# A graph network on one core: in the first layer, five plain float32 tiles (1, 4, 7, 10, 13) in place of four (2, 6, 10, 14)

## The edit

In the first layer of each graph the plain tiles are 1, 4, 7, 10 and 13; in the second and third they remain 2, 6, 10 and 14. The count of split units per graph goes from 72 to 70, and with it the place in the ring of buffers that each later split unit takes. The other lines carry the choice per layer into the waits.

```diff
@@ -80,9 +80,10 @@
 
 
 
-NATIVE = (2, 6, 10, 14)
-SPLIT_TILES = [t for t in range(T) if t not in NATIVE]
-SPLIT_UNIT = [t not in NATIVE for _, t, _ in UNITS]
+
+NATIVE = ((1, 4, 7, 10, 13), (2, 6, 10, 14), (2, 6, 10, 14))
+SPLIT_TILES = [(layer, t) for layer in range(L) for t in range(T) if t not in NATIVE[layer]]
+SPLIT_UNIT = [t not in NATIVE[layer] for layer, t, _ in UNITS]
 SPLIT_PER_GRAPH = sum(SPLIT_UNIT)
 
 
@@ -143,7 +144,7 @@
 
 def split_tiles(layer, t):
 
-    return layer * len(SPLIT_TILES) + sum(1 for s in SPLIT_TILES if s <= t)
+    return sum(1 for s in SPLIT_TILES if s <= (layer, t))
 
 
 def count(u, chosen):
@@ -460,7 +461,7 @@
             elif layer > 0:
                 act.wait_ge(s_h, CHUNKS * b + (layer - 1) * G + t // TG + 1)
                 act.wait_ge(s_unit, NU * b + last_unit(layer - 1, t) + 1)
-            xs = xs_full if t in NATIVE else xs_hi
+            xs = xs_full if t in NATIVE[layer] else xs_hi
             nc.scalar.activation(xs[:, t], feat[:, t], ACT.Copy, scale=dinv[:, t:t + 1]).then_inc(s_xhi, 1)
 
         def wait_buffer(eng, b, end, u):
@@ -661,7 +662,7 @@
                 nc.vector.tensor_tensor(newton[:], newton[:], root[:], ALU.mult).then_inc(s_newton, 1)
 
         def split_x_lo(dve, b, layer, t):
-            if t in NATIVE:
+            if t in NATIVE[layer]:
                 return
             dve.wait_ge(s_xhi, L * T * b + layer * T + t + 1)
             nc.vector.scalar_tensor_tensor(out=xs_lo[:, t], in0=feat[:, t], scalar=dinv[:, t:t + 1],
@@ -862,17 +863,17 @@
 
         def gather_unit(pe, b, end, u):
             layer, t, h = UNITS[u]
-            if h == 0 and t in NATIVE:
+            if h == 0 and t in NATIVE[layer]:
                 pe.wait_ge(s_xhi, L * T * b + layer * T + t + 1)
             elif h == 0:
-                pe.wait_ge(s_xlo, L * len(SPLIT_TILES) * b + split_tiles(layer, t))
+                pe.wait_ge(s_xlo, len(SPLIT_TILES) * b + split_tiles(layer, t))
             if t == 0 and layer > 0:
                 pe.wait_ge(s_zsb, CHUNKS * b + (layer - 1) * G + 2 * h + 2)
             elif t == 0 and end:
                 pe.wait_ge(s_rel_act, 2 * b - 1 + h)
                 pe.wait_ge(s_rel_dve, 2 * b - 1 + h)
             pair = (2 * h, 2 * h + 1)
-            if t in NATIVE:
+            if t in NATIVE[layer]:
                 if layer == 0:
                     pe.wait_ge(s_turned, NV * b + PER_J * (t // TG) + PER_J)
                 for g in pair:
@@ -1009,7 +1010,7 @@
                 if u in BIAS_AT:
                     g = BIAS_AT.index(u)
                     pool.wait_ge(s_xhi, L * T * b + (L - 1) * T + (g + 1) * TG)
-                    pool.wait_ge(s_xlo, L * len(SPLIT_TILES) * b + split_tiles(L - 1, (g + 1) * TG - 1))
+                    pool.wait_ge(s_xlo, len(SPLIT_TILES) * b + split_tiles(L - 1, (g + 1) * TG - 1))
                     h = feat[:, g * TG:(g + 1) * TG]
                     nc.gpsimd.tensor_tensor(h, h, bias[:, L - 1:L].broadcast_to([P, TG, P]), ALU.add).then_inc(s_hb, 1)
```

## What the kernel has to compute

```python
def _L0_gnn_ref(x, adj, W1, b1, W2, b2, W3, b3):
    deg = jnp.sum(adj, axis=-1)
    dinv = jnp.power(deg + EPS, -0.5)
    adj_norm = dinv[:, :, None] * adj * dinv[:, None, :]
    # _gcn(h, W, b, act) = act((adj_norm @ h) @ W + b)
    h = _gcn(x, adj_norm, W1, b1, relu) + x
    h = _gcn(h, adj_norm, W2, b2, relu) + h
    h = _gcn(h, adj_norm, W3, b3, None) + h
    return h

def _L1_gnn_ref(x, adj, W_w, W_b, A, gate_w, gate_b):
    h = x @ W_w.T + W_b
    e = (h @ A) @ h.T
    e = e + e.T
    attention = softmax(where(adj > 0, e, NEG), axis=1) * adj
    h_prime = relu(attention @ h)
    coeff = concatenate([x, h_prime], axis=-1) @ gate_w + gate_b
    return coeff * x + (1.0 - coeff) * h_prime
```

## Baseline

| | |
|---|---|
| median of three runs | 2299.15 us |
| profiled execution, its own time / span | 2301.39 us / 2299.6 us |
| granted TensorE clock, mean | 0.995 of full |
| busy: TensorE, VectorE, ScalarE, GpSimd | 2157.7, 1837.7, 1610.5, 591.2 us |
| L682 VectorE `a_lo`, x576 | 697.9 us, mean 1233 ns |
| L479 ScalarE `a_hi`, x512 | 533.4 us, mean 1053 ns |
| L629 VectorE transpose, x224 | 269.1 us, mean 1227 ns |
| L879 TensorE plain product, x768 | 354.0 us, mean 592 ns |
| L886, L888, L890 TensorE split products, x1152 each | 423.5, 359.4, 356.3 us |
| idle before L886 until VectorE's `a_lo` was there | 17.2 us |

### One profiled run, no edit

The page is one execution under the profiler, slowest core; times in us unless marked ns, Lnnn a source line. Parts: engine busy times, 40 slices in busy tenths (PEclk is TensorE's granted clock), DMA queues, the critical chain, the costliest instruction groups (busy, mean ns, idle before and its releaser), DMA issues.

```text
span 2299.6 us, 26173 instructions
## 1 busy us (share of the span) xinstructions
PE 2157.7 (94%) x8328; PEld 1460.1 (63%) x8328; DVE 1837.7 (80%) x2743; ACT 1610.5 (70%) x2511; POOL 591.2 (26%) x217
## 2 busy tenths in 40 slices
PE   0699999999999999999999999999999999999997
PEld 0477656766577665776657766677656766577754
DVE  5777879878898778986798868987779878898754
ACT  3687775878758677686767867587775877755474
POOL 0001460016500263012620127001470015500164
PEclk9999999999999999999999999999999999999999
DMA  9243475435845277453755429453475435730001
GB/s 261 87 147 124 113 168 145 160 124 134 177 127 176 102 157 162 138 174 95 165 143 160 160 73 197 117 190 124 106 168 145 162 129 129 172 83 0 33 17 43
DMA packets 357721, 303.83 MB, mean 132 GB/s; under 512 B 25680, under 2 KB 316624, under 8 KB 357584
## 3 DMA queue, kind: packets, MB, share of 16 engines
q1 hardware_dynamic: 334608, 285.37, 46.3%
q10 hardware_dynamic: 22976, 16.79, 3.0%
HBM read 276.89 MB, written 25.17 MB: 131 GB/s over the span
## 4 chain that ended last, share of the span: by engine, by line
PE 75%; DVE 19%; DMA 2%; issue 2%; POOL 1%; ACT 1%; SPq 1%; DVEq 0%; POOLq 0%; ACTq 0%
PE ps_z L991 17%; PE ps_z L879 12%; PE ps_z L886 9%; PE ps_z L888 9%; PE ps_z L890 9%; DVE a_lo L682 6%; PE ps_e L975 5%; PE ps_e L977 4%; PE ps_e L979 4%; DVE ps_e L702 2%; DVE adj_t L629 2%; PE ps_e L901 2%; DMA first<-in_adj_dram 2%; DVE prob L813 2%; DVE feat L706 1%
## 5 line engine op out<-in xcount | busy, mean ns | idle before, releaser
L682 DVE TENSOR_TENSOR a_lo<-adj_t,a_hi 128x1024 fp32r<-128x1024 f32 x576 | 697.9, 1233 | 91.3 <-ACT a_hi L479 89.2
L479 ACT ACTIVATE a_hi<-adj_t 128x1024 fp32r<-128x1024 f32 x512 | 533.4, 1053 | 183.1 <-PE ps_z L890 182.5
L1025 POOL TENSOR_TENSOR prob<-prob,adj_t 128x2048 f32<-128x2048 f32 (+1 forms) x128 | 479.2, 3743 | 262.8 <-ACT prob L589 262.8
L991 PE MATMUL ps_z<-prob,h_norm 128*128 128x512 f32 x1024 | 459.4, 592 | 11.6 <-issue 10.4
L886 PE MATMUL ps_z<-a_hi,xs_lo 128*128 128x512 f32 x1152 | 423.5, 449 | 27.7 <-DVE a_lo L682 17.2
L888 PE MATMUL ps_z<-a_hi,xs_hi 128*128 128x512 f32 x1152 | 359.4, 393 | 0.0
L890 PE MATMUL ps_z<-a_lo,xs_hi 128*128 128x512 f32 x1152 | 356.3, 391 | 0.0
L879 PE MATMUL ps_z<-adj_t,xs_full 128*128 128x512 f32 x768 | 354.0, 592 | 0.0
L1014 POOL TENSOR_TENSOR feat<-feat,bias 128x512 f32<-128x512 f32 x32 | 66.5, 2079 | 1093.1 <-DVE xs_lo L667 1093.1
L991 PEld LDWEIGHTS ps_z<-prob,h_norm 128*128 128x128 f32 x1024 | 193.2, 189 | 215.3 <-issue 205.8
L886 PEld LDWEIGHTS ps_z<-a_hi,xs_lo 128*128 128x128 f32 x1152 | 207.3, 190 | 139.1 <-issue 94.8
(11 more groups left out here) (88 smaller groups left out, 2142.8 us busy)
## 6 DMA issues: line engine op xcount, KB each, us to landing
deg_rows<-in_adj_dram SPq DMA_DIRECT2D x224, 512.0 KB, 4.5
stage<-in_adj_dram SPq DMA_DIRECT2D x896, 128.0 KB, 3.3
first<-in_adj_dram ACTq DMA_DIRECT2D x32, 256.0 KB, 13.1
first<-in_adj_dram SPq DMA_DIRECT2D x32, 256.0 KB, 14.9
x_dram<-feat SPq DMA_DIRECT2D x32, 256.0 KB, 2.4
feat<-in_x_dram SPq DMA_DIRECT2D x60, 128.0 KB, 3.7
h_dram<-h_rows SPq DMA_DIRECT2D x40, 192.0 KB, 2.1
h_in<-h_dram ACTq DMA_DIRECT2D x120, 64.0 KB, 3.2
```

The source lines that it names most:

```text
L479: nc.scalar.activation(a_hi[BUFFER[u]][:], half_columns(t, h), ACT.Copy).then_inc(s_hi_act, 1)
L682: nc.vector.tensor_tensor(a_lo[BUFFER[u]][:], half_columns(t, h), a_hi[BUFFER[u]][:].bitcast(F32), ALU.subtract).then_inc(s_lo, 1)
L991: last = nc.tensor.matmul(ps_z[g], h_norm[t % 2][:], natural(prob[t % RINGC][:], g), start=t == 0, stop=t == T - 1)
L1025: nc.gpsimd.tensor_tensor(r, r, adj_t[:, t, cols], ALU.mult).then_inc(s_prob, 1)
```

## A guess before measuring

Early in the first layer VectorE's preparation holds TensorE back, later TensorE alone sets the pace. About 1.9 us gained in each of seven graphs, 13 us, less 5.5 us for plain tiles, nets about 7.5 us: 2292 us, range 2287 to 2300.

## Measured

New time over old: 0.9936, so faster.

The changed kernel takes 2285.35 us, the median of six runs (2283.87 to 2287.39), against 2298.91 us for the kernel before in the same comparison (six runs, 2296.57 to 2302.91): 13.6 us less, a ratio of 0.9936 with a 95% interval of 0.9926 to 0.9947. The profiled execution took 2283.87 us, with a span of 2282.0 us and a mean granted clock of 0.997.

A forecast was written before the change was run, and what follows sets the result against it.

The forecast's parts named there:

- The price of a plain tile: First layer, TensorE: one more plain tile adds 0.69 us in each graph, 5.5 us over eight.
- The waits gained: First layer, TensorE's waits for VectorE's low parts: about 1.9 us gained per graph in seven graphs, 13 us.
- the low part of x for tile 1: First layer, between the emptied accumulators and the second unit: this VectorE work goes, 0.26 us.
- the wait before the third unit: First layer: goes because plain tile 1 leaves units three and four needing no low part, 0.89 us.
- one later wait: First layer, before unit 10: should go as VectorE has two fewer units to make, 0.6 to 0.8 us.
- The strongest way to the other side: First layer: waits only move to units 5, 7 or 11, 5.5 us is paid, 2304.6 us; slower: 0.11.
- The first graph: First layer of the first graph: without old work to finish, it only pays for the plain tile, 0.69 us.
- everything outside the first layer: Later layers, the attention and the clock: no term in the predicted sum, neither gain nor loss.

## Afterwards

### Why the prediction was right in direction and too small

**The main cause.** In the first layer of the graphs behind the first, VectorE's queue (low parts, transposes of the new adjacency, relu of the old graph) could not keep up with TensorE through the first twelve units: in the trace of the second graph it had no recorded idle time there, and TensorE waited for its low parts before the second, third, tenth and twelfth unit. With tiles 1 and 4 plain in place of 2 alone (tile 6 comes later), VectorE makes eight low parts instead of ten up to the twelfth unit, and TensorE gets a plain unit to multiply while VectorE is behind. The layer, from its first product to that of the next layer, went from 54.99 to 53.37 us in the second graph. With the clock's part taken out on both sides, by filling a wait in the attention with products that compute nothing, the changed kernel is 10.1 us faster (2283.57 against 2293.71 us), of the 13.6 us measured. The other 3.3 us came from TensorE's clock in the attention.

**The price of a plain tile: right.** The prediction took 0.69 us more of TensorE's time per graph, as a plain tile (float32) takes TensorE longer than a split one. After the change a plain tile takes 3.44 us (352.98 to 356.88, less a third of a split unit, 0.46 us), against 2.73 us for a split tile (357.78 to 360.51).

**The waits gained: right in kind, too small.** The prediction summed 1.9 us per graph, from 0.26 us (the low part of x for tile 1), 0.89 us (the wait before the third unit) and 0.6 to 0.8 us (one later wait). The net gain of 1.62 us and the 0.70 us paid make 2.3 us. What was missing: the small wait before the tenth unit (its start at 364.81 is 0.17 us late), and some 0.1 us behind each wait that went, where the second group follows the first after 0.53 to 0.58 us instead of 0.46 us. In seven graphs that is about 3 us. The later wait was also put at "unit 10"; counted from zero as the units are, the unit that starts at 368.47 is unit 11, the twelfth. This changed no number.

**Why the waits go: only half said.** The prediction let the wait before the third unit go because tile 1 became plain, and the later wait because VectorE had two units less to make. The first does not stand alone: with tile 1 plain and still four plain tiles (1, 6, 10, 14), the third unit did not wait, but two later ones did (0.81 and 0.65 us), the layer took 54.99 us as before, and the time was unchanged (2297.52 us, ratio 0.9997, 0.9987 to 1.0006). With five plain tiles that begin with tile 2 (2, 4, 7, 10, 13) the early waits stayed, the later ones went, the layer took 54.48 us, 0.51 us less, and the kernel 2293.82 us, part of which can be the clock's. Only both together give the 1.62 us: here a queue that is behind pays at its latest point, and an earlier wait removed is waited for again there unless work leaves the queue too. No run had four plain tiles with two of them before the twelfth unit, as 1, 4, 10 and 14; so that the fifth tile itself is needed, and its 0.70 us worth paying, is not shown.

**The strongest way to the other side did not come.** The prediction feared that the waits would move to later units and the plain tiles' 5.5 us (0.69 us in eight graphs) be paid for nothing. With tile 1 moved alone they did move; with the five plain tiles of the change they did not.

**The first graph was said only to pay.** In the two profiles it did not: from its first product to the second graph's it took 271.03 us before and 271.05 us after. In all these profiles the first products of the program take 1.05 us a group, as behind a fall of the clock, before they take 0.62 us, though the granted clock is given as 1.00 there; in the profile after the quicker pace came 0.55 us earlier, counted from the first product to the end of the second unit (78.64 to 83.35 us against 78.90 to 84.16 us). Between the two kernels with the wait filled the change cost this graph 0.83 us (271.15 and 271.98 us). This is under 1 us of the sum.

**The step that failed outright: everything outside the first layer was taken to stay as it was, the clock with it.** The prediction's sum held the waits of the layer and the price of the plain tile, and put the rest at nothing without a reason. A quarter of the gain came from a stage that the change does not touch. In the attention TensorE waits for VectorE in every graph, up to 1.80 us and 12.6 us in all; in five graphs of the profile before, the granted clock then fell to 0.50 (1.2 GHz), and the first such graph took 276.59 us where the one ahead of it took 275.14 us. With products in that wait the kernel before took 2293.71 instead of 2298.77 us, 5.1 us less; the changed kernel gained only 1.8 us by the same (2285.35 to 2283.57 us, from two comparisons). The difference, 3.3 us, belongs to the measured 13.6 us. The profile of before had the hint: a mean granted clock of 0.995, and graphs of two lengths. The Trainium skill, in the page "TensorE: Matmul & The Clock Gate", section "HAM oscillation — how this bites in real kernels", tells of a kernel that waits for transfers in each step of its loop and pays for the throttled clock each time anew. The trace agrees in kind for five successive graphs of the kernel before, behind a wait for VectorE of 1.80 us.

With about 3 us more from the waits and 3.3 us from the clock, the predicted net gain of 7.5 us becomes the 13.6 us measured, within the few tenths of these sums. What stays open is why the changed kernel meets fewer falls: the wait is 1.80 us in both, and its place in time differs, by the 1.6 us that each graph is shorter. In the profiles the falls come in graphs that follow each other: five in the kernel before, three with the plain tiles 2, 4, 7, 10 and 13, two with 1, 6, 10 and 14, and a single one after the change. Their number does not follow the length of a graph alone: two kernels whose graphs take 275.0 to 275.2 us without a fall had five and two.

### What to carry to other kernels

When a queue on another engine is behind over a stretch, count the work it must finish up to the last unit that waits; a change that helped the first wait alone was paid back at the last here. Measure a wait from start to start of the matmuls, not by the idle time that is recorded, which here left out 0.2 to 0.3 us of each (before the third unit 2.26 less 1.37 is 0.89 us, recorded as 0.63). Before summing a gain, compare the lengths of equal rounds (here graphs): where they differ, something outside the change varies, and a shift of the schedule can move it.

### What the runs showed of the hardware that was not expected

Behind a wait of TensorE of 1.80 us, amid work that keeps it busy 94% of the span, the granted clock could fall to 0.50, at about 1.45 us a time (graphs of 276.59 and 275.14 us); but not each time: in the kernel before it fell in five of the six graphs whose windows are shown, and in the changed kernel in one of six. With the wait filled but for 0.20 us, none was followed by a fall in either kernel. The mean granted clock of the timed runs shows the same: 0.994 to 0.998 in the kernel before, 0.998 or 0.999 with its wait filled. The spread of the times shrank from 7.7 us (25 runs, 2294.23 to 2301.93) to 2.1 us (ten runs, 2292.68 to 2294.77): work that computes nothing made the kernel faster and steadier. The spread alone is a weak sign of it, since the ten runs with the plain tiles 2, 4, 7, 10 and 13 lay within 2.6 us though the clock fell in three graphs of their profile.
